# A language-model tower: token bias as a matmul row, norm from the accumulator, and a new order of VectorE's steps

**Trace summary.** One profiled execution on the slowest core, in us unless ns is written; L12 is line 12 of the kernel. 1 busy time (PEld: TensorE's weight loads), 2 busy tenths in 40 slices (PEclk: granted clock), 3 DMA queues, 4 the chain that ended last, 5 costly groups with the idle time before them and its releaser, 6 DMA issues.

```text
span 1855.9 us, 30118 instructions
## 1 busy us (share of the span) xinstructions
PE 1596.6 (86%) x10087; PEld 850.8 (46%) x10149; DVE 1295.9 (70%) x2170; ACT 886.8 (48%) x1870; POOL 711.3 (38%) x1026
## 2 busy tenths in 40 slices
PE   5888979879897998979988888988989889898985
PEld 3344444445444444444444444444444444544542
DVE  5678676676766767667775768757677586767754
ACT  3254544445444454444554445454454545445453
POOL 3336162452515435053351625425153261624322
PEclk9899999999998999989999999999999999999987
DMA  7435152441515335152441524424163341524010
GB/s 260 121 91 142 37 154 72 132 114 60 151 47 149 97 94 142 39 148 86 112 133 53 137 69 131 114 87 131 40 163 88 111 125 39 154 74 114 13 35 23
DMA packets 145233, 189.39 MB, mean 102 GB/s; under 512 B 11904, under 2 KB 104384, under 8 KB 145088
## 3 DMA queue, kind: packets, MB, share of 16 engines
q1 hardware_dynamic: 129672, 137.04, 25.9%
q0 software_dynamic: 15360, 50.34, 9.9%
q10 hardware_dynamic: 56, 0.00, 0.0%
HBM read 123.25 MB, written 64.09 MB: 101 GB/s over the span
## 4 chain that ended last, share of the span: by engine, by line
DVE 36%; PE 25%; ACT 17%; issue 15%; DMA 4%; POOL 1%; DVEq 0%; SPq 0%; ACTq 0%; POOLq 0%
DVE catB L1056 6%; DVE catT L1061 5%; DVE xn L1158 3%; DVE bst L1071 3%; ACT dec L916 3%; DVE hbuf L1078 2%; PE mma L261 2%; PE mmc L261 2%; PE mma L262 2%; PE mma L263 2%; PE mmc L263 2%; PE mmc L262 2%; PE mmb L261 2%; DVE amax L1161 2%; DVE hbuf L1148 2%
## 5 line engine op out<-in xcount | busy, mean ns | idle before, releaser
L1061 DVE SCALAR_TENSOR_TENSOR catT<-catB,catT 128x512 f16<-128x512 f32 x180 | 171.1, 950 | 106.1 <-ACT catT L867 106.1
L458 POOL TENSOR_SCALAR_AFFINE_SELECT dec<-dec 128x512 f32<-128x512 f32 x64 | 44.2, 691 | 513.2 <-ACT dec L916 512.6
L1056 DVE STREAM_TRANSPOSE catB<-catq 128x512 f32<-128x512 f32 x180 | 196.9, 1094 | 0.6 <-DMA catq<-cat_scr 0.6
L261 PE MATMUL mmb<-wo,oT 128*128 128x512 f16 x196 | 93.1, 475 | 114.4 <-DVE oT L1143 114.4
L261 PE MATMUL mma<-wt,catT 128*128 128x512 f16 x384 | 150.7, 393 | 5.3 <-DVE catT L1052 2.1
L262 PE MATMUL mma<-wt,catT 128*128 128x512 f16 x384 | 150.1, 391 | 0.0
L263 PE MATMUL mma<-wt,catT 128*128 128x512 f16 x384 | 149.5, 389 | 0.0
L261 PE MATMUL mmc<-wt,catT 128*128 128x512 f16 x384 | 146.3, 381 | 2.1 <-DVE catT L1052 2.1
L867 ACT ACTIVATE catT<-catB 128x512 f16<-128x512 f32 x180 | 111.5, 620 | 74.5 <-DVE catB L1056 74.5
L263 PE MATMUL mmc<-wt,catT 128*128 128x512 f16 x384 | 146.2, 381 | 0.0
L262 PE MATMUL mmc<-wt,catT 128*128 128x512 f16 x384 | 146.2, 381 | 0.0
(11 more groups left out here) (325 smaller groups left out, 4841.1 us busy)
## 6 DMA issues: line engine op xcount, KB each, us to landing
cat_scr<-cat SPq DMA_DIRECT2D x60, 768.0 KB, 3.2
catq<-cat_scr SPq DMA_DIRECT2D x240, 192.0 KB
cumb<-cum_scr SPq DMA_DIRECT2D x64, 256.0 KB, 3.8
out_dram<-obuf SPq DMA_DIRECT2D x64, 256.0 KB, 2.0
k32T<-in_L_tok_W_dram SPq DMA_DIRECT2D x8, 256.0 KB, 6.5
cat<-n_L_tok_ngram_table_dram,idx_now POOLq DMA_INDIRECT x128, 3.6
vs<-in_L_tok_W_dram SPq DMA_DIRECT2D x4, 256.0 KB, 8.1
cat<-L_tok_unigram_table_dram,idx_now POOLq DMA_INDIRECT x64, 4.6
```

What stands on the lines that cost most here:

```text
L261: nc.tensor.matmul(mm, act_hi, w_hi_, start=first, stop=False)
L1056: V.transpose(catB_slot(c, g).rearrange("p (q m i) -> p m q i", q=KD, m=4), catq[:, c % 2, :, g, :].rearrange("p m (j q) -> p m q j", q=KD ...
L1061: V.scalar_tensor_tensor(catT[:, g, 1, :], catB_slot(c, g), SW, catT[:, g, 0, :], ALU.mult, ALU.subtract).then_inc(cat_lo[g], 1)
```

**Starting point.**

- median of 3 runs: 1852.82 us (1852.77 to 1853.5)
- profiled execution, own time: 1857.61 us
- its span in the profile: 1855.9 us
- PE busy: 1596.6 us (86%)
- VectorE (DVE) busy: 1295.9 us (70%)
- ScalarE (ACT) busy: 886.8 us (48%)
- GpSimd (POOL) busy: 711.3 us (38%)
- chain that ended last: DVE 36%, PE 25%, ACT 17%, issue 15%, DMA 4%
- granted clock, mean: 0.954

**Computes.**

```python
concat = [uni[ids], ngram[hash2], ngram[hash3]]          # 8192 x 1536
out = concat @ W + b                                     # 1536 x 512, then bias
h = out * rsqrt(mean(out*out) + 1e-6) * norm_w
h = h + attn(layernorm(h))     # linear attention with decay, 4 heads, rms norm, Wo
h = h + ffn(layernorm(h))      # activations in 8-bit steps, ternary weights
```

**Change tried.** The bias, scaled and split in a high and a low float16 row (rows 0 and 32 of a 64-row tile that is zero elsewhere), is added by one more matmul at the end of the third group. `tok_out` and its semaphore are gone: `mean_square` and `tok_norm` read the PSUM bank, with the scale taken up in the square and in the rms constants, and the waits on `h0_ok` become waits on `h_ok` (the norm). In `a_phase` the calls of VectorE are in another order.

```diff
+            pool.memset(bias_r[:, :], 0.0).then_inc(const_set, 1)
+            pool.memset(sw_rows[:, :], SW).then_inc(const_set, 1)
...
-                                  k == 0, k == NG * KD - 1)
+                                  k == 0, False)
+                if g == NG - 1:
+                    last = nc.tensor.matmul(tok_bank(c)[:, :], sw_rows[:, :], bias_r[:, :], start=False, stop=True)
...
-                            pe.wait_ge(h0_ok, tiles(b, n - 2))
+                            pe.wait_ge(h_ok, tiles(b, n - 2))
...
             def mean_square(b, c):
-                act.wait_ge(h0_ok, tiles(b, c))
-                copy(junk[:, :], hbuf[:, c % TS, :], ACT.Square, accum_out=ms[:, c % 2:c % 2 + 1]).then_inc(ms_ok, 1)
+                act.wait_ge(tok_mm[NG - 1], tiles(b, c))
+                copy(junk[:, :], tok_bank(c)[:, :], ACT.Square, scale=SW ** -2, accum_out=ms[:, c % 2:c % 2 + 1]).then_inc(ms_ok, 1)
...
-            def tok_out(b, c):
-                dve.wait_ge(tok_mm[NG - 1], tiles(b, c))
-                V.scalar_tensor_tensor(hbuf[:, c % TS, :], tok_bank(c)[:, :], SW ** -2, bias_b[:, :], ALU.mult, ALU.add).then_inc(h0_ok, 1)
...
-                V.scalar_tensor_tensor(hbuf[:, c % TS, :], hbuf[:, c % TS, :], rms_r[:, c % 2:c % 2 + 1], normt_b[:, :],
+                V.scalar_tensor_tensor(hbuf[:, c % TS, :], tok_bank(c)[:, :], rms_r[:, c % 2:c % 2 + 1], normt_b[:, :],
...
                     if nxt and t >= 1:
                         cat_split(b, n, 1)
-                        cat_transpose(b, n, 2)
                     if t >= 1:
                         oT_split(b, c - 1)
                     dve.wait_ge(sc_mm, tiles(b, c))
                     dve.wait_ge(dec_ok, tiles(b, c))
                     V.scalar_tensor_tensor(p32[:, :], score_bank(c, nxt)[:, :], ...
-                    if nxt:
+                    if nxt and t >= 1:
+                        cat_transpose(b, n, 2)
+                    if nxt and t == 0:
+                        cat_split(b, n, 2)
+                    if nxt and t >= 1:
+                        tok_norm(b, n - 1)
+                    if nxt and t >= 1:
                         cat_split(b, n, 2)
                     if nxt and t < TM - 1:
                         cat_transpose(b, n + 1, 0)
-                    if nxt and t >= 1:
-                        tok_norm(b, n - 1)
...
                         quantise_begin(b, c - 1)
-                    if nxt:
-                        tok_out(b, n)
```

More of the change, by code:

```diff
@@ L66, in lm_tower_kernel @@
         wffn = sb("wffn", [P, KD, D], bf16)
-        bias_b = sb("bias_b", [P, D])
+        bias_hi = sb("bias_hi", [64, D], f16)
+        bias_r = sb("bias_r", [64, D], f16)
+        sw_rows = sb("sw_rows", [64, P], f16)
         normt_b = sb("normt_b", [P, D])
@@ L134, in lm_tower_kernel @@
         obuf = sb("obuf", [P, 2, D])
+        bias_b = xn2
         wabs = sb("wabs", [P, 1]); alpha = sb("alpha", [P, 1]); ainv = sb("ainv", [P, 1])
@@ L155, in lm_tower_kernel @@
         wf_hi, wf_lo, wabs_ok, wabs_mm, alpha_step, fq_step, fq_tr = map(sem, "wf_hi wf_lo wabs_ok wabs_mm alpha_step fq_step fq_tr".split())
-        fq_ok, sp_gate, h0_ok, ms_ok, rms_u_ok, rms_ok, h_ok = map(sem, "fq_ok sp_gate h0_ok ms_ok rms_u_ok rms_ok h_ok".split())
+        fq_ok, sp_gate, ms_ok, rms_u_ok, rms_ok, h_ok = map(sem, "fq_ok sp_gate ms_ok rms_u_ok rms_ok h_ok".split())
         bst_ok, mv_ok, ln_u_ok, ln_ok, xn_ok, xn_tr, xnT_hi = map(sem, "bst_ok mv_ok ln_u_ok ln_ok xn_ok xn_tr xnT_hi".split())
@@ L177, in lm_tower_kernel @@
         first_copied = sem("first_copied")
+        bias_hi_ok, bias_ok = sem("bias_hi_ok"), sem("bias_ok")
         round_ok, wo_in, wo_hi, wo_lo = map(sem, "round_ok wo_in wo_hi wo_lo".split())
@@ L394, in _ @@
             pool.memset(one_c[:, :], 1.0).then_inc(const_set, 1)
+            pool.memset(bias_r[:, :], 0.0).then_inc(const_set, 1)
+            pool.memset(sw_rows[:, :], SW).then_inc(const_set, 1)
             pool.memset(magic_c[:, :], MAGIC).then_inc(const_set, 1)
             pool.memset(nmagic_c[:, :], -MAGIC).then_inc(const_set, 1)
-            pool.wait_ge(const_set, 9)
+            pool.wait_ge(const_set, 11)
             for m, op, mul, step in ((ident, ALU.not_equal, 1, -1), (ident16, ALU.not_equal, 1, -1), (upto, ALU.is_ge, -1, 1)):
@@ L437, in rms @@
                 i = slice(c % 2, c % 2 + 1)
-                inv_sqrt(b, c, ms[:, i], ms_ok, rms_u[:, i], rms_u_ok, rms_r[:, i], rms_ok, ALU.mult, 1.0 / D, ALU.add, RMS_EPS)
+                up = SW ** 4
+                inv_sqrt(b, c, ms[:, i], ms_ok, rms_u[:, i], rms_u_ok, rms_r[:, i], rms_ok, ALU.mult, up / D, ALU.add, up * RMS_EPS)
             def layer(b, c):
@@ L679, in q_phase @@
                     yq_transpose(b, p2)
-                    pe.wait_ge(h0_ok, tiles(b, c0 + 2))
+                    pe.wait_ge(h_ok, tiles(b, c0 + 2))
                 v_proj(b, c0 + 1)
@@ L690, in q_phase @@
                     ffn(b, p2, trb)
-                pe.wait_ge(h0_ok, tiles(b, c0 + 3))
+                pe.wait_ge(h_ok, tiles(b, c0 + 3))
                 v_proj(b, c0 + 3)
@@ L813, in _ @@
                     if g == 0 and c >= 2:
-                        pe.wait_ge(h0_ok, c - 1)
+                        pe.wait_ge(h_ok, c - 1)
+                    if c == 0 and g == NG - 1:
+                        pe.wait_ge(bias_ok, 2)
                     tok_matmul(0, c, g)
@@ L1011, in _ @@
             act.wait_ge(small_in, 64)
+            copy(bias_hi[:, :], bias_b[0:64, :], ACT.Copy, scale=SW).then_inc(bias_hi_ok, 1)
             copy(wf[:, :, :, 0], wf32[:, :, :], ACT.Copy, scale=SW).then_inc(wf_hi, 1)
@@ L1354, in _ @@
             dve.wait_ge(small_in, 64)
+            dve.wait_ge(bias_hi_ok, 1)
+            dve.wait_ge(const_ok, 3)
+            V.tensor_copy(bias_r[0:1, :], bias_hi[0:1, :]).then_inc(bias_ok, 1)
+            V.scalar_tensor_tensor(bias_r[32:33, :], bias_b[32:33, :], SW, bias_hi[32:33, :], ALU.mult, ALU.subtract).then_inc(bias_ok, 1)
             dve.wait_ge(wf_hi, 1)
@@ L1359, in _ @@
                     first_cat_split(c, g)
-                tok_out(0, c - 1)
                 tok_norm(0, c - 1)
@@ L1367, in _ @@
                             apply_absolute_value=True).then_inc(wabs_ok, 1)
-            tok_out(0, TM - 1)
             tok_norm(0, TM - 1)
```

**Forecast.** No engine was taken as full: in three of a block's four token steps one chain of VectorE and ScalarE bounds the loop. 1852.8 - 94 (saved) + 6 (bias matmul) + 1 (set-up) = 1766 us, between 1746 and 1806.

**Effect.** New time over old: 0.9479, so faster.

The changed kernel takes 1755.84 us (median of 4 runs, 1755.73 to 1757.93) against 1852.8 us beside it: a ratio of 0.9479, with a 95% interval of 0.9463 to 0.9496, so 97 us less. The profiled execution took 1755.86 us with a span of 1754.1 us.

The account below looks back on a forecast made before the run.

Parts of the forecast that it names:

- The hole behind oT: VectorE's idle 2.38 us behind oT takes the 1.08 us transpose and the norm, saving 1.3 us a step.
- a split that is less stretched by GpSimd: The split, 1.06 us behind oT, comes later than GpSimd's work beside it, saving about 0.4 us a step.
- The eviction does not pay by itself in the middle steps: Ahead of oT, removing the 0.69 us eviction only lengthens VectorE's idle 0.42 us, as ScalarE's piece stays.
- The first step of a block: VectorE waits 1.65 us for the accumulator; without the eviction ScalarE's square starts at once, oT about 1.2 us sooner.
- The bias matmul: One added TensorE matmul per tile, 0.39 us, on the chain about once a block: 6 us, at most 25 us.
- The way to a slower kernel: Another wait holds the hole's far end and all bias matmuls lie on the path: 1878 us; slower: chance 0.04.
- The sum: Saving over a block's steps: 6.3 us a block, 94 us in 15 blocks, before added costs.
- set-up: Added work in the kernel's set-up, about 1 us.

**Why the prediction was right.**

The time fell from 1852.8 to 1755.84 us; 1766 us had been forecast, for the reason that turned out to be the main one. The main cause of the 97 us is the new order of VectorE's calls: with the order alone, the eviction left in, the kernel took 1774.15 us, 79 of the 97 us; with the eviction taken away alone, 1843.31 us, 10 of them.

**The hole behind oT: right, and right in size.** In the middle steps of a block VectorE idled 2.38 us behind the low half oT of the attention output, until ScalarE had the high half of the third feature group. The prediction filled it with the transpose and the norm and counted 2.38 - 1.08 = 1.3 us, and 0.4 us for a split that is less stretched by GpSimd: 1.7 us. Measured from oT to the attention residual: 1055.52 - 1048.16 = 7.36 us before, 996.60 - 990.91 = 5.69 us after, so 1.67 us. The split's share was smaller, 1.06 to 0.80 us.

**The eviction does not pay by itself in the middle steps: right.** The prediction said that the work taken from ahead of oT only lengthens VectorE's idle time there, because ScalarE's rounding and mean square end later. It went from 0.42 to 0.98 us with the eviction gone alone, and to 1.99 us with the transpose gone too.

**What was missed in the middle steps: GpSimd.** The steps became 2.5 us shorter, not 1.7. The other 0.8 us is the quantiser's input xn2, 1.68 us before and 0.89 us after. Nothing in the change touches it; it now runs less beside GpSimd's two low-half splits, because the norm and its statistics come sooner, and with them GpSimd's next work: GpSimd's first split starts 1003.98 - 1002.30 = 1.68 us ahead of xn2, where it was 0.89 us before. That this overlap costs time on the chain was tried by itself: with GpSimd's later gathers put behind its splits in the kernel of before, xn2 took 0.56 us on average instead of 1.13, and the kernel 1798.05 us against 1856.58 us. The Trainium skill, "SBUF — State Buffer", section "Who interferes with whom", has the rule behind it: VectorE's second pair of SBUF ports is GpSimd's too, and an instruction of VectorE that uses it waits until GpSimd's instruction is through; an instruction with at most one SBUF operand, outside the two-port modes, does not. The traces agree in both: the norm beside GpSimd took 1.50 us from SBUF and 0.73 us from the accumulator. For xn2 itself, whose one large operand is in SBUF, no row here names the mode it runs in.

**The first step of a block: about the right size, the wrong reason.** The prediction let oT come 1.2 us sooner there because the eviction was gone and ScalarE's square could start on the accumulator at once. The wait for the accumulator that it built on, 1.65 us, stands in only six of 15 blocks (1.65 to 2.76 us). On the mean of the 15, oT came 0.85 us sooner. The kernel's loop does two blocks a pass; in a second one oT came 1.0 us sooner (12.66 to 11.64 us from the masked scores), but the eviction alone gave 0.1 us of it, 12.52 us, and the order alone all of it, 11.65 us. With the transpose put back ahead of oT, and the square still on the accumulator, it was 12.65 us again, and the kernel took 1767.89 us. It is the transpose that left VectorE's queue ahead of oT that counts there. In 11 of the 15 blocks VectorE's queue is the later one in that step, and not ScalarE's; in the other four VectorE idles 0.30 to 1.11 us for ScalarE's half, three of them at a granted clock of 0.70.

**The eviction's own worth was not where it was looked for.** Of its 10 us alone about half comes from the last step of the first block of a pass (20.09 to 19.29 us), where the norm had been stretched to 1.52 us beside GpSimd and took 0.74 us from the accumulator. Some 3 us more stand in the last step of the second block, which took 18.3 us at a granted clock of 0.91 and 17.3 us at 1.00, with the eviction and without; that part is not shown to be the eviction's. In the new order the eviction is worth 18 us (1774.15 to 1755.84 us), again because the norm reads one operand from PSUM: about 0.65 us in each middle step.

**The bias matmul: a small cost, as forecast.** It was set at 6 us, and at most 25 us if every tile's were on the path. Two more of them per tile cost 6.7 us, where 28 us had been expected if all lay on the path. Those runs differ by 9 us among themselves, and part of the difference went with a lower granted clock, so the price of one is shown only as a few us. The chain of the changed kernel holds the bias matmul 27 times for 0.32 us, 8.6 us in all. The way to a slower kernel, all 64 on the path, was not taken: TensorE still waits 56.4 us for oT, which leaves room for them.

**The sum.** 6.3 us a block had been forecast, 5.9 us less the bias matmul. From one block's decay sums to the next, the mean of 15 blocks is (1781.2 - 110.8) / 15 = 111.36 us before and (1679.6 - 112.4) / 15 = 104.48 us after: 6.88 us a block, 103 us in the profiled executions, less 1.6 us of set-up (forecast: 1 us). That the total is so near is partly luck, for its parts missed both ways. On the mean of the 15 blocks the way to the first oT gave 0.9 us (1.2 counted), each of the two middle steps 2.4 us (1.7 counted) and the last step 1.5 us (1.7 counted), and 0.3 us were lost between the last oT and the next block (nothing counted). The spans differ by 101.8 us and the medians by 97 us, because the profiled execution of before was itself 5 us above its median.

**What to carry to other kernels.**

Taking work from an engine pays only in a stretch where that engine's queue is the one that ends last; where another engine holds the next step, the freed time turns into idle time. Look in the timeline for an idle stretch that stands on the chain, and move into it work from behind it whose inputs are already there: here that gave 79 of 97 us with not one instruction less. And read the duration of the same instruction at several places: a VectorE row that takes twice or three times its shortest time beside GpSimd is a cost that can be moved, by another order on GpSimd or by reading one operand from PSUM.

**What the runs showed of the hardware that was not expected.**

An instruction of VectorE that came while GpSimd had two instructions back to back got through behind the second in one place and behind the first in another. In the first step of a block after the change VectorE's split takes 2.28 us, in VectorE's and GpSimd's timelines:

```profile
969.84 2.28 DVE L1073 SCALAR_TENSOR_TENSOR catT<-catB,catT 128x512 f16<-128x512 f32 x1 [1.23 <-ACT catT L878]
```

```profile
969.30 1.16 POOL L506 TENSOR_TENSOR st<-st 128x512 f16<-128x512 f32 x1
970.41 1.16 POOL L470 TENSOR_TENSOR kd<-kd 128x512 f16<-128x512 f32 x1
```

GpSimd's second instruction ends at 971.57, the split at 972.12, 0.55 us later; undisturbed it takes 0.68 us. So it got through only behind the second one. With the order alone, the norm that took 1.50 us from 1003.37 us on came between two others, in GpSimd's timeline:

```profile
1003.17 1.16 POOL L482 TENSOR_TENSOR pT<-p,pT 128x512 f16<-128x512 f32 x1 [1.53 <-ACT pT L971]
1004.28 1.49 POOL L485 TENSOR_TENSOR stdec<-st,ex 128x512 f32<-128x512 f32 x1
```

It was through at 1004.87, 0.54 us behind the end of the first, and it was GpSimd's second that took longer, 1.49 us where it took 1.04 us in the changed kernel. What decides between the two is not shown.

TensorE's granted clock fell to the lower of its two levels after a wait in the first step of a block. TensorE's timeline in the changed kernel:

```profile
964.69 0.26 PE L265 MATMUL sco<-vs,pT 128*128 128x128 f16 x1 [4.39 <-POOL pT L489]
...
967.21 0.63 PE L266 MATMUL mma<-wt,catT 128*128 128x512 f16 x1
967.63 0.63 PE L267 MATMUL mma<-wt,catT 128*128 128x512 f16 x1
...
970.13 0.38 PE L265 MATMUL mma<-wt,catT 128*128 128x512 f16 x1
970.34 0.38 PE L266 MATMUL mma<-wt,catT 128*128 128x512 f16 x1
```

It waits 4.39 us for GpSimd's half of the scores, and the matmuls behind follow each other at 0.42 us, the pace of the lower level (1.2 GHz), then at 0.21 us again (2.4 GHz). The granted clock over that stretch, 961.95 to 973.15 us, is 0.70; it was 0.85 in the same stretch before (0.69 to 0.71 in five other blocks of the same kind), and is 1.00 in the three steps behind it. The way to the first oT was 11.20 us there, 11.14 us before the change, so in that block the gain of the first step was lost to the clock. In two other blocks of the same kind, at 0.83, it took 10.1 us after the change. In the middle steps before the change the clock made no difference: 20.28 us from the first oT to the second at 0.92 and at 1.00.
